# Two graph layers on 8 cores: the leftover rows of the streamed blocks in one packed matmul

### Which function is being tuned?

```python
# first layer
h = item_feat @ W_item.T + b_item
b = x @ W_user.T + b_user
x = layernorm(x + relu(adj @ h + b))
# second layer
msg = x @ W + B
sens = exp(-(1 / adj - 1) ** 2 / (2 * 0.5 * 0.5))
weights = where(adj < 1.0, sens, 0.0)
x = layernorm(x + weights @ msg)
```

### What does the change do?

In a streamed block, the last 30 of the 46 leftover rows join the tile of 98 rows, which becomes a full tile. The 16 rows that remain are stored three times, one copy under another, as a unit of 48 rows at the end of the block. The feature rows to match are feat_high, feat_low, feat_high (copies one, two, three). ScalarE makes `high` of all 48 rows, VectorE replaces the third copy by raw - high, and one matmul for each bank does what three passes did. The own units keep their 79 tiles. The block's last unit was a pair of tiles (two tiles in a 512 wide block) and is the unit of 48 rows now; the 46 row tile, a unit by itself in the middle of the block, is gone. A wide block has 40 units as before.

```diff
+    def nodes(self, b, t):
+        short = self.TILE_AT[self.SHORT]
+        if b is None or t not in (self.MIXED, self.PACKED):
+            return list(range(self.TILE_AT[t], self.TILE_AT[t + 1]))
+        if t == self.MIXED:
+            return list(range(self.TILE_AT[t], self.TILE_AT[t + 1])) + list(range(short + self.PACK, self.TILE_AT[self.SHORT + 1]))
+        return list(range(short, short + self.PACK)) * 3
...
-            while t < self.TILES:
-                held = 1
-                while held < most and t + held < self.TILES and self.PAD[t + held] == self.PAD[t]:
-                    held += 1
-                self.units.append((b, list(range(t, t + held))))
+            in_order = [self.STREAMED[i:i + most] for i in range(0, len(self.STREAMED), most)] + [[self.PACKED]]
+            for pos, held in enumerate(in_order, 1):
+                self.units.append((b, held))
...
+                if packed:
+                    rows = 3 * PACK
+                    packed_high, packed_low = feat_high[0:rows, pl.PACKED, :], feat_low[0:rows, pl.PACKED, :]
...
+                    nc.vector.tensor_scalar(packed_low, f32(packed_low), takes_low[0:rows, 0:1], None, ALU.mult).then_inc(pack_step, 1)
+                    dve.wait_ge(pack_step, 4)
+                    nc.vector.scalar_tensor_tensor(packed_high, f32(packed_high), takes_high[0:rows, 0:1], f32(packed_low),
+                                                   ALU.mult, ALU.add).then_inc(feat_low_ready, 1)
...
-                    nc.vector.tensor_tensor(low[x % RAW][0:rows, 0:cols], raw[x % RAW][0:rows, 0:cols],
-                                            f32(high[x % HALVES][0:rows, 0:cols]), ALU.subtract).then_inc(low_ready, 1)
+                    if pl.units[x][1] == [pl.PACKED]:
+                        third = high[x % HALVES][2 * PACK:rows, 0:cols]
+                        nc.vector.tensor_tensor(third, raw[x % RAW][2 * PACK:rows, 0:cols], f32(third), ALU.subtract).then_inc(low_ready, 1)
+                    else:
+                        nc.vector.tensor_tensor(low[x % RAW][0:rows, 0:cols], raw[x % RAW][0:rows, 0:cols],
+                                                f32(high[x % HALVES][0:rows, 0:cols]), ALU.subtract).then_inc(low_ready, 1)
...
+                    if tiles == [pl.PACKED]:
+                        pe.wait_ge(low_ready, x + 1)
+                        rows = pl.rows(b, pl.PACKED)
                         for acc, at, wide in pieces(x):
+                            last = nc.tensor.matmul(acc, feat_high[0:rows, pl.PACKED, :], move_high[0:rows, at:at + wide],
+                                                    start=False, stop=True)
```

More of the change, by code:

```diff
@@ L29, in __init__ @@
         self.TILE = tiles_of(self.OTHERS) + tiles_of(self.OWN)
+        self.SHORT = len(tiles_of(self.OTHERS)) - 1
+        self.MIXED = len(self.TILE) - 1
+        self.PACKED = len(self.TILE)
+        self.PACK = self.TILE[self.SHORT] + self.TILE[self.MIXED] - P
+        assert 0 < self.PACK <= 16 and 3 * self.PACK <= P
         self.PAD = [rows if rows == P else P if rows > P // 2 else -(-rows // 16) * 16 for rows in self.TILE]
@@ L33, in __init__ @@
         self.TILE_AT = [sum(self.TILE[:t]) for t in range(self.TILES + 1)]
+        self.STREAMED = [t for t in range(self.TILES) if t != self.SHORT]
+        self.FEATURES = [P if t == self.MIXED else self.TILE[t] for t in range(self.TILES)] + [3 * self.PACK]
+        self.FEATURES_AT = [sum(self.FEATURES[:t]) for t in range(len(self.FEATURES) + 1)]
         self.FIRST_OWN = full + self.LAST
@@ L76, in __init__, with rows, pad @@
         self.place_stages()
+    def rows(self, b, t):
+        return self.FEATURES[t] if b is not None else self.TILE[t]
+    def pad(self, b, t):
+        return self.FEATURES[t] if b is not None else self.PAD[t]
+    def nodes(self, b, t):
[5 more added lines that the diff above has]
+        return list(range(short, short + self.PACK)) * 3
     def place_units(self):
@@ L105, in place_units @@
             most = 2 * self.WIDE // self.WIDTH[b]
-            t, pos = 0, 0
             self.block_start.append(len(self.units))
-            while t < self.TILES:
-                held = 1
-                while held < most and t + held < self.TILES and self.PAD[t + held] == self.PAD[t]:
-                    held += 1
-                self.units.append((b, list(range(t, t + held))))
+            in_order = [self.STREAMED[i:i + most] for i in range(0, len(self.STREAMED), most)] + [[self.PACKED]]
+            for pos, held in enumerate(in_order, 1):
+                self.units.append((b, held))
                 end = len(self.units) - 1
-                t, pos = t + held, pos + 1
                 self.unit_at[b, pos] = end
@@ L126, in place_units @@
             self.offset.append(at)
-            at += sum(self.PAD[t] for t in tiles) * (self.OWN if b is None else self.WIDTH[b])
+            at += sum(self.pad(b, t) for t in tiles) * (self.OWN if b is None else self.WIDTH[b])
         self.ADJ = at
@@ L252, in two_graph_layers @@
     GROUPS = len(pl.groups)
+    FEATURES, FEATURES_AT, PACK = pl.FEATURES, pl.FEATURES_AT, pl.PACK
     OWN_TILES = len(pl.own_tiles)
@@ L279, in two_graph_layers @@
         feat_at = -(-nc.sbuf_base // 32) * 32
-        feat_high = sb("feat_high", [P, TILES, D], F32R)
-        feat_low = sb("feat_low", [P, TILES, D], F32R)
+        feat_high = sb("feat_high", [P, len(FEATURES), D], F32R)
+        feat_low = sb("feat_low", [P, len(FEATURES), D], F32R)
         over_features = {place: nc.alloc_sbuf_tensor_at(f"over{place[2]}_{place[1]}", [P, OWN], F32,
-                                                        offset=feat_at + (place[2] * TILES + place[1]) * D * 4)
+                                                        offset=feat_at + (place[2] * len(FEATURES) + place[1]) * D * 4)
                          for place in sorted(set(pl.place)) if place[0] == "over"}
         high = [sb(f"high{i}", [P, SLOT], F32R) for i in range(HALVES)]
+        weights_at = -(-nc.sbuf_base // 32) * 32
         weights = [sb(f"weights{i}", [P, OWN]) for i in range(WBUFS)]
+        bias_rows = nc.alloc_sbuf_tensor_at("bias_rows", [2 * HALF_ROWS, TB * D], F32R, offset=weights_at)
+        pick = nc.alloc_sbuf_tensor_at("pick", [2 * HALF_ROWS, P], F32R, offset=weights_at + TB * D * 4)
+        pick_rows = nc.alloc_sbuf_tensor_at("pick_rows", [2 * HALF_ROWS, P], F32, offset=weights_at + (TB * D + P) * 4)
         msg = sb("msg", [P, MSGS, D])
@@ L291, in two_graph_layers @@
         x_last = sb("x_last", [D, pl.WIDTH[LAST]])
-        bias_rows = sb("bias_rows", [2 * HALF_ROWS, TB * D], F32R)
-        pick = sb("pick", [2 * HALF_ROWS, P], F32R)
-        pick_rows = sb("pick_rows", [2 * HALF_ROWS, P])
+        takes_low = sb("takes_low", [P, 1])
+        takes_high = sb("takes_high", [P, 1])
         w_item_sb = sb("w_item_sb", [D, D])
@@ L357, in two_graph_layers @@
         pick_ready = sem("pick_ready")
+        pack_step = sem("pack_step")
         feat_high_ready = sem("feat_high_ready")
@@ L424, in area @@
         def area(x):
-            tiles = pl.units[x][1]
-            return pl.PAD[tiles[0]], len(tiles) * width(x)
+            b, tiles = pl.units[x]
+            return pl.pad(b, tiles[0]), len(tiles) * width(x)
         def pieces(x):
@@ L529, in group @@
             g = pl.groups[o]
-            return range(g * TB, min((g + 1) * TB, TILES))
+            return range(g * TB, min((g + 1) * TB, len(FEATURES)))
         feature_banks = [spare, second_own[0], second_own[1]]
@@ L540, in load_items @@
             def load_items(o):
-                cols = sum(TILE[t] for t in group(o))
-                at = pl.TILE_AT[group(o)[0]]
+                cols = sum(FEATURES[t] for t in group(o))
+                at = FEATURES_AT[group(o)[0]]
                 sync.dma_start(item[o][:, 0:cols], item_t[:, at:at + cols]).then_inc(first_items_loaded[o], 16)
@@ L748, in feature_low_half @@
                 part = slice(tiles[0], tiles[-1] + 1)
+                packed = pl.PACKED in tiles
                 dve.wait_ge(feat_high_ready, o + 1)
@@ L751, in feature_low_half @@
                                         group_bank(o)[:, 0:len(tiles) * D].rearrange("p (t d) -> p t d", t=len(tiles)),
-                                        f32(feat_high[:, part, :]), ALU.subtract).then_inc(feat_low_ready, 1)
+                                        f32(feat_high[:, part, :]), ALU.subtract).then_inc(pack_step if packed else feat_low_ready, 1)
+                if packed:
+                    rows = 3 * PACK
+                    packed_high, packed_low = feat_high[0:rows, pl.PACKED, :], feat_low[0:rows, pl.PACKED, :]
+                    dve.wait_ge(ident_ready, 1)
+                    nc.vector.tensor_reduce(takes_low[:], ident[:, PACK:2 * PACK], mybir.AxisListType.X, ALU.add).then_inc(pack_step, 1)
+                    dve.wait_ge(pack_step, 2)
```

(45 more changed lines are left out.)

### Where does the old version spend its time?

One profiled execution on the slowest core, in us unless ns is written; L12 is line 12 of the kernel. 1 busy time (PEld: TensorE's weight loads), 2 busy tenths in 40 slices (PEclk: granted clock), 3 DMA queues, 4 the chain that ended last, 5 costly groups with the idle time before them and its releaser, 6 DMA issues.

```text
span 1361.7 us, 14911 instructions; the slowest of 8 cores (1356.3 to 1361.7 us)
## 1 busy us (share of the span) xinstructions
PE 1324.9 (97%) x5940; PEld 1040.5 (76%) x5940; DVE 1133.9 (83%) x982; ACT 1072.6 (79%) x799; POOL 23.9 (2%) x50
## 2 busy tenths in 40 slices
PE   5999999999999999999999999999999999999897
PEld 4777777777778777777777777877777777778774
DVE  3568887898899888998889879988898889988975
ACT  3556777787888878888888788888887888898973
POOL 1100000000000000000000000000000000000000
PEclk9999999999999999999999999999999999999999
DMA  9979999999999999999999999999999999789950
GB/s 284 307 247 312 342 338 341 341 332 330 334 339 341 317 338 334 341 327 337 318 342 338 327 323 343 336 321 334 328 338 335 298 316 336 267 274 326 330 175 20
DMA packets 69093, 425.87 MB, mean 313 GB/s; under 512 B 7966, under 2 KB 9856, under 8 KB 29216
## 3 DMA queue, kind: packets, MB, share of 16 engines
q1 hardware_dynamic: 63648, 406.07, 89.1%
q0 software_dynamic: 4800, 18.66, 4.4%
q10 hardware_dynamic: 576, 0.20, 0.1%
HBM read 421.05 MB, written 3.84 MB: 312 GB/s over the span
## 4 chain that ended last, share of the span: by engine, by line
PE 88%; DMA 4%; DVE 4%; ACT 2%; issue 1%; SPq 0%; DVEq 0%; ACTq 0%
PE stream L959 21%; PE stream L968 20%; PE stream L963 20%; PE second_own L1005 9%; DMA raw<-adj 3%; PE first_own L968 3%; PE first_own L959 3%; PE first_own L963 3%; DVE low L880 2%; PE both_own L1005 2%; PE second_own L933 1%; PE stream L983 1%; PE spare L1026 1%; ACT high L704 1%; DMA x_own<-item_t 1%
## 5 line engine op out<-in xcount | busy, mean ns | idle before, releaser
L880 DVE TENSOR_TENSOR low<-raw,high 128x2048 fp32r<-128x2048 f32 (+5 forms) x429 | 884.5, 2073 | 168.7 <-ACT high L704 167.4
L704 ACT ACTIVATE high<-raw 128x2048 fp32r<-128x2048 f32 (+5 forms) x429 | 743.8, 1737 | 204.4 <-PE stream L968 137.1
L959 PE MATMUL stream<-high,feat_high 128*128 128x512 f32 (+4 forms) x1422 | 386.5, 394 | 7.7 <-ACT high L704 4.1
L968 PE MATMUL stream<-low,feat_high 128*128 128x512 f32 (+4 forms) x1422 | 366.9, 380 | 7.4 <-DVE low L880 7.2
L963 PE MATMUL stream<-high,feat_low 128*128 128x512 f32 (+4 forms) x1422 | 367.2, 381 | 0.0
L968 PEld LDWEIGHTS stream<-low,feat_high 128*128 128x128 f32 (+2 forms) x1422 | 259.5, 189 | 61.4 <-DVE low L880 11.0
L963 PEld LDWEIGHTS stream<-high,feat_low 128*128 128x128 f32 (+2 forms) x1422 | 261.1, 189 | 51.9
L959 PEld LDWEIGHTS stream<-high,feat_high 128*128 128x128 f32 (+2 forms) x1422 | 254.7, 190 | 60.3 <-ACT high L704 11.1
L1005 PE MATMUL second_own<-weights,msg 128*128 128x512 f32 x260 | 122.3, 593 | 0.0
L875 DVE SCALAR_TENSOR_TENSOR weights<-raw 128x1250 f32<-128x1250 f32 x68 | 98.8, 1454 | 1.9 <-PE both_own L1005 1.9
L697 ACT ACTIVATE weights<-weights 128x1250 f32<-128x1250 f32 x71 | 87.6, 1233 | 0.1
(11 more groups left out here) (157 smaller groups left out, 613.5 us busy)
## 6 DMA issues: line engine op xcount, KB each, us to landing
raw<-adj SPq DMA_DIRECT2D x311, 1024.0 KB, 10.4
raw<-adj SPq DMA_DIRECT2D x78, 625.0 KB, 9.7
raw<-adj SPq DMA_DIRECT2D x25, 837.0 KB, 10.4
over<-adj POOLq DMA_DIRECT2D x6, 625.0 KB, 14.3
x_blk<-x_t POOLq DMA_DIRECT2D x7, 512.0 KB, 10.6
early_weights<-weights POOLq DMA_DIRECT2D x5, 625.0 KB, 10.1
raw<-early_weights SPq DMA_DIRECT2D x5, 625.0 KB, 3.9
y<-item_t POOLq DMA_DIRECT2D x10, 256.0 KB, 6.4
```

Source lines behind the costliest of these rows:

```text
L704: nc.scalar.activation(high[x % HALVES][0:rows, 0:cols], raw[x % RAW][0:rows, 0:cols], ACT.Copy).then_inc(high_ready, 1)
L880: nc.vector.tensor_tensor(low[x % RAW][0:rows, 0:cols], raw[x % RAW][0:rows, 0:cols], f32(high[x % HALVES][0:rows, 0:cols]), ALU.subtract) ...
L959: nc.tensor.matmul(acc, feat_high[0:TILE[t], t, :], move_high[0:TILE[t], i * wide_all + at:i * wide_all + at + wide], start=starts and i = ...
L968: last = nc.tensor.matmul(acc, feat_high[0:TILE[t], t, :], move_low[0:TILE[t], i * wide_all + at:i * wide_all + at + wide], start=False, s ...
```

### What were the times without the change?

| | before |
|---|---|
| time, median of 3 runs | 1364.38 us (1363.95 to 1364.88) |
| the profiled execution's own time | 1363.75 us |
| its span on the slowest core | 1361.7 us |
| granted TensorE clock, mean of each core | 0.994 to 0.997 |
| PE busy | 1324.9 us (97%) |
| DVE busy | 1133.9 us (83%) |
| ACT busy | 1072.6 us (79%) |
| TensorE's share of the chain that ended last | 88% |
| DMA | 425.87 MB, mean 313 GB/s |

### What did the forecast say?

TensorE, busy 97% of the span, was taken to bound the kernel. Wide blocks +5 us, blocks 0, 1 and 8 +1.8, last block -0.8: about +5, less existing waits +4, so 1368 us, range 1360 to 1373.

### What happened to the run time?

The edit hardly moved the run time (+0.36%).

The changed kernel takes 1369.97 us (median of 5 runs, 1368.15 to 1372.03) beside 1364.88 us for the kernel before (5 runs, 1363.95 to 1366.39): a ratio of 1.0036, with a 95% interval of 1.0025 to 1.0047. It is 5.1 us slower, though 36 matmuls are gone from the streamed blocks (5906 in all for 5940: the packed feature rows need two more).

The account below looks back on a forecast made before the run.

Parts of the forecast that it names:

- -0.8 for the last block: End of the run: the last block has no successor to wait for a readout, so it wins 0.8 us.
- A matmul costs by its number, not its rows: TensorE in streamed blocks: 46 rows take as long as 128, so 36 matmuls fewer are worth some 8 us.
- The wide blocks lose more at the readout than they win: Ends of six wide blocks: each wins 0.9 us, loses 1.7 waiting for ScalarE's readout; +0.8 a block, +5 in all.
- The ends of blocks 0, 1 and 8 cost 1.8 us together: Block ends without an apply there: each wins 0.45 to 0.9 us and loses 1.1 to 1.5, together +1.8.
- About 1 us of it is hidden where TensorE waits already: Between 200 and 280 us, TensorE already idles 2.9 us, so a stall may cost nothing: +5 becomes +4 us.
- The way to the other side: Block ends: ScalarE reaches the readout early enough, 8 us arrive whole, 1356.5 us; faster by over 0.2% had chance 0.22.

Follow-up runs that it names:

- the run meant for it: Changed kernel, with the readout ahead of the next block's second `high` only at the ends of blocks 0, 1 and 8: 1370.38 us, ratio 1.0016.

### Why was the prediction right, and where a step of it was off?

The main cause of the slowdown is the order of units at the end of a block. The short packed unit stands last, and TensorE then waits for ScalarE's readout of the sums, which ScalarE reaches only behind a weights step and the `high` of the next block's second unit: 12.5 us of such waits in nine block ends, for 3.6 us in three before. Behind the longest of them TensorE's clock falls as well, which costs 1.5 us each time. With the 46 row tile moved to the end and nothing packed a wide block took 147.42 us, as good as the 147.35 of the changed kernel, where it took 146.83 before; with the packed unit in the middle it took 145.88. (The total with the order alone was slower by a ratio of 1.0030, 1.0015 to 1.0046, but it carries waits for loads: with the packed unit in the middle the ratio on the same chip was 1.0011.) And with the bytes of the large loads halved the changed kernel took 1367.81 us, the one before 1357.67, the one with the packed unit in the middle 1351.24: the same packing costs 10.1 us or wins 6.4 by its place alone.

Point by point, for the forecast of 1368 us (1360 to 1373), measured 1369.97. The forecast's terms (+0.8 in each of six wide blocks, +1.8 for three other block ends together, -0.8 for the last block) add up to 5.8 us, where it wrote 5.

- *A matmul costs by its number, not its rows, 0.23 us each, 36 of them 8 us.* It held. In the trace before, the mean of the matmuls on 128 rows in the third pass is 391 ns (the line below), and 388 ns on 46 rows. The packed unit in the middle makes a wide block 0.95 us shorter, where four matmuls fewer were put at 0.9; with half loads the eight cores' last readout comes 7.6 us earlier in the median, and the total is 6.4 us lower.

```profile
L968 PE MATMUL stream<-low,feat_high 128*128 128x512 f32 x1232 | 332.3, 391 | 0.8 <-DVE low L880 0.7
```

- *The wide blocks lose more at the readout than they win.* The mechanism held, its size was off. The prediction had ScalarE reading 3.2 us after the own unit's end and TensorE standing 1.7 us, +0.8 us a block. The readout did start 3.2 us behind it (391.37 to 394.60), but TensorE got through the packed unit and the apply in 3.0 us instead of 2.6 and so stood less, 1.34 us: 1.01 for the first bank and 0.33 for the second. A block grew by 0.51 us.
- *The ends of blocks 0, 1 and 8 cost 1.8 us together.* This is the step that failed: it counted the waits and not what they do to the clock. At the ends of blocks 0 and 1 TensorE stood 2.74 and 2.07 us on the slowest core, for 1.33 and 1.39 before, and then ran at half clock. The waits themselves were sized well: with half loads they are 2.74, 2.07 and 1.64 us at the three ends, for 1.33, 0.87 and 0.87, together 3.4 us more against 1.8 us of matmuls saved. The clock comes on top, at 1.5 us a fall: with half loads, where nothing hides it, blocks 1 and 2 grew by 1.6 and 2.3 us, each with one fall in it. The 1.5 us are read from the kernel with nothing packed and the 46 row tile last, where the clock fell after block 8 on four cores and not on the other four, and their last blocks took 111.8 and 110.3 us.
- *About 1 us of it is hidden where TensorE waits already.* Right in kind, too small. Blocks 1 and 2 lost 3.8 us with half loads and 1.2 us with full ones, so 2.6 us went into time that TensorE spent waiting for loads anyway. The errors are of opposite sign, and that the total came out near is in part luck.
- *The way to the other side: with an early readout the 8 us arrive whole, 1356.5 us.* With the readout early at all block ends the kernel took 1369.68 us beside 1367.7 for the one before on that chip. The readout was in time; the loads were not. From 120 to 240 us the cores of the kernel before draw 340 to 342 GB/s each, with the DMA share at 1.00, and those of the kernel with the packed unit in the middle 337 to 339, with TensorE busy 117.7 to 118.9 of 120 us. The bytes are the same, so a faster TensorE should find the buffers empty sooner: ScalarE's waits for loads on the eight cores were 38 to 73 us in the kernel before and 55 to 127 us with the packed unit in the middle. The first of these is from the other chip, and no trace of the kernel before was taken on the second; that loads hold the gain back is shown by the runs with half loads, not by this comparison.

On the rate, the Trainium skill, HBM Reference, section Specifications (TRN2), gives an effective bandwidth per core of about 358 GB/s when both cores of a domain stream. The measured 340 GB/s, at a DMA share of 1.00, is 5% under it.

With the readout early a wide block took 146.55 us and not the 145.88 of the packed unit in the middle. Of these 0.67 us the trace shows 0.40: 10 us into each wide block TensorE waits that long for VectorE's `low`, which the kernel with the packed unit in the middle does not do. That it comes of the `high` that now stands behind the readout fits, but was not tested, and the other 0.27 us stay open. Block 0 grew by 2.5 us: 1.4 are the longer wait behind it, and the other 1.1, by which TensorE came later to its end, were not taken apart. The low clock's cost shows between cores but was never isolated in a total: the run meant for it was covered by waits for loads.

### What carries over to other kernels?

Before a short unit of work is put last in a phase, look at what the next phase waits for, and at how much of the other engine's program stands ahead of it: the last unit is the cover for that. Work saved in front of such a wait is worth nothing; saved anywhere else it may be worth its full price. And where loads run at their ceiling, test a change of the compute once with the loads halved: it separates what the change does from what the supply lets through.

### What did the runs show of the hardware that was not expected?

A wait of TensorE is paid twice when its clock falls behind it. Timeline of the kernel before at the end of block 1, then of the changed kernel (groups of four matmuls, by their starts):

```profile
245.31 1.45 PE L959 MATMUL stream<-high,feat_high 128*128 128x512 f32 x4 [1.39 <-ACT y L652]
...
246.59 1.09 PE L963 MATMUL stream<-high,feat_low 128*128 128x512 f32 x4
...
247.52 1.07 PE L968 MATMUL stream<-low,feat_high 128*128 128x512 f32 x4
```

```profile
247.60 1.45 PE L1006 MATMUL stream<-high,feat_high 128*128 128x512 f32 x4 [2.07 <-ACT y L675]
...
248.88 1.57 PE L1011 MATMUL stream<-high,feat_low 128*128 128x512 f32 x4
...
250.26 1.91 PE L1017 MATMUL stream<-low,feat_high 128*128 128x512 f32 x4
```

Behind a wait of 1.39 us the second group follows the first by 1.28 us and the third by 0.93. Behind 2.07 us it is 1.28 and 1.38: here the clock falls not during the wait but 1.7 us after it, in the middle of dense work. Over all 21 falls behind the block ends of the changed kernel it began 0.3 to 1.7 us after the wait's end in 20, and 0.6 us before it in one. At the end of block 8, behind 1.64 us, it fell on five cores of eight; at the ends of the wide blocks, behind 1.01 us, on none. The length of the wait alone does not decide: with the 46 row tile last and nothing packed the clock fell on four of eight cores behind 1.17 us and on four of eight behind 2.24, and in the kernel before it stayed up behind 1.33 us on all eight and behind 1.84 on one. The Trainium skill, TensorE: Matmul & The Clock Gate, section "What's actually happening", has the gate at one of two levels, 4/8 or 8/8; the windows' 0.83 fit a mean of the two, with a third of the 10 us at the lower, and a window of 1 us inside a fall (250 to 251 us in the changed kernel) shows 0.50.

The cores are also more regular than the spread of the totals lets one think. With half loads each of blocks 3 to 7 took the same time within 0.05 us on all eight cores, and the totals of the kernel before spread over 0.8 us (4 runs), for 7.6 us with full loads on the same chip (13 runs).
